# A graph layer on one Trainium2 core: three of eighty gathers as row transfers, and ScalarE's loop work given to VectorE

## The chip, the cores and the metric

The kernel runs on one core of a Trainium2 chip. Its time is the device time in microseconds (us), the median of the executions shown. TensorE (PE) multiplies and transposes, VectorE (DVE) and ScalarE (ACT) work element by element, GpSimd (POOL) makes the indirect gathers, and SyncE (SP) issues transfers. ScalarE can issue transfers too. The engines run side by side, each through its own program in order, and wait for one another by semaphores.

## What is computed

The layer takes 12500 nodes `x` of 64 features and 212500 edges with 64 features each, sorted by their target `dst`:

```python
h = jnp.maximum(_layernorm(x), 0.0)
msg = relu(concatenate([h[src], edge_attr_64], axis=1) @ W_pre + b_pre)
z_sum = segment_sum(msg, dst); deg = segment_sum(ones, dst)
z = z_sum / maximum(deg, 1.0)[:, None]
out = x + where(deg > 0, relu(z @ W_up + b_up) + h, h)
```

## The kernel before

The edges are cut into 415 chunks of 512 and a tail of 20. A chunk is a buffer `comb` of 128 partitions by 4 by 128: in its left half the rows `h[src]`, in its right half the edge features. There are ten such buffers (`RING`), used in turn.

The path of a chunk: SP loads the edge features (L244). POOL fetches the node rows with four indirect gathers of 128 rows each (`gather`, L409). TensorE transposes the four blocks into PSUM (`turn`, L583), ScalarE copies them to SBUF (`chunk`, L497), TensorE multiplies by `W_pre` (L589), VectorE makes the message with a `max` against the bias (L819). VectorE has compared the targets with a counter (`onehot`, L812); TensorE multiplies message by `onehot` (L599), and VectorE adds the window of 64 nodes to the accumulator `acc` (L832), and the degrees likewise (L829, L834). In the programs the steps of neighbouring chunks are interleaved: TensorE transposes chunk n, multiplies n - 1 and sums n - 2; VectorE does `onehot` of n, the message of n - 1 and the adding of n - 2.

The first 15 chunks and the normalization of the nodes, whose result is stored to `h_table` in device memory, stand ahead of the loop. The loop has 40 bodies of ten chunks. POOL may write a buffer when the chunk that used it ten chunks ago has been transposed (`turned`), and SP loads edges by the same rule (L293).

One gather of forty isn't made by POOL: in 39 of the 40 bodies the fourth block of the chunk `ROW_U` is fetched row by row with 128 transfers of 256 bytes, 64 issued by SP and 64 by ScalarE. Each engine loads eight node numbers into registers with one instruction (L229) and issues eight transfers (L233), once behind each of eight chunks (`ROW_AT`); the transfer's address is the node number times the row's size. SP has read the 128 numbers into `row_idx` before (L324). TensorE waits for the rows ahead of the transposition of that chunk (L579 to L581).

In every step of five chunks the nodes of one range of 150 are done. ScalarE copies their sums to `sums` (`stage`, L502), TensorE projects them (L606, L607), VectorE makes the result from the projection, `x` and `h` (`finish`, L840 to L852), and SP stores it (L310) and loads the next parts of `x` and `h` (L301, L302). The indices of five chunks are loaded at a time (L240). Behind the loop stand the tail, two more ranges of nodes, and a way for inputs whose windows don't hold, which isn't taken here.

Of the kernel before, what the change touches and what calls it, by code (L numbers as in the profile page):

```python
# [5 lines left out]
def gnn_kernel(nc, x, src, dst, edge, W_pre, b_pre, W_up, b_up, out):  # L6
# [3 lines left out]
    N, D = x.shape  # L10
# [23 lines left out]
    BODIES = (STEPS - LAG) // 2  # L34
    assert LAG + 2 * BODIES == STEPS
# [5 lines left out]
    ROW_U = 2  # L41
    ROW_K = U + ROW_U
    ROW_J = J - 1
    ROW_HALF = P // 2
    ROW_AT = range(2, 10)
    ROW_CUTS = [q * ROW_HALF // len(ROW_AT) for q in range(len(ROW_AT) + 1)]
    ROW_DONE = 16 * ROW_HALF // 2
    assert all(sum(ROW_CUTS[q + 1] - ROW_CUTS[q] for q in range(h, len(ROW_AT), 2)) * 16 == ROW_DONE for h in range(2))
    assert ROW_K == (FIRST + ROW_U) % RING and ROW_U <= ROW_AT[0]

# [9 lines left out]
    FIN = 150  # L60
    HALF = FIN // 2
    NP = 125
    LOOP_FIN = STEPS - LAG
    EXTRA = (N - LOOP_FIN * FIN) // (2 * NP)
    G_FIN = N // (2 * NP)
    assert LOOP_FIN * FIN + EXTRA * 2 * NP == N and G_FIN * 2 * NP == N and LOOP_FIN == 2 * BODIES
# [20 lines left out]
    src_tiles = src[0:TAIL0].rearrange("(c p j) -> c p j", p=P, j=J)  # L87
    src_steps = src[0:TAIL0].rearrange("(i u p j) -> i p u j", i=STEPS, u=U, p=P)
    edge_chunks = edge[0:TAIL0, :].rearrange("(c p j) f -> c p j f", p=P, j=J)
    x_main = x[0:MAIN, :].rearrange("(p k) f -> p k f", k=NK)  # L90

    h_table = nc.dram_tensor("h_table", [N, D], f32)
    h_main = h_table[0:MAIN, :].rearrange("(p k) f -> p k f", k=NK)

    with ExitStack() as ctx:
# [43 lines left out]
        src_idx = [sb(f"src_idx{k}", [P, U, J], i32) for k in range(2)]  # L139
        row_idx = sb("row_idx", [1, P], i32)  # L140
# [18 lines left out]
        sums = sb("sums", [P, 2, 2, NP])  # L159
        more_sums = [sums, sb("more_sums", [P, 2, 2, NP])]  # L160
        x_part, h_part, res = ([sb(f"{name}{k}", [NP, 2, D]) for k in range(2)] for name in ("x_part", "h_part", "res"))
        xh, upd = sb("xh", [NP, 2, D]), sb("upd", [NP, 2, D])
# [3 lines left out]
        deg_max = sb("deg_max", [NP, 2])  # L166
        deg_inv = sb("deg_inv", [NP, 2])
# [11 lines left out]
        x_in = [sem(f"x_in{g}") for g in range(len(PIECES))]  # L179
        idx_in = [sem(f"idx_in{k}") for k in range(2)]  # L180
# [16 lines left out]
        row_idx_in, row_loads_begun = sem("row_idx_in"), sem("row_loads_begun")  # L197
        act_rows_begun = sem("act_rows_begun")
        rows_by_sp, rows_by_act = ([sem(f"rows_by_{name}{h}") for h in range(2)] for name in ("sp", "act"))
# [22 lines left out]
        def nodes_of(tensor, first, p):  # L222
            return tensor[bass.ds(first, 2 * p), :].rearrange("(s p) f -> p s f", s=2)
# [14 lines left out]
        def _(sp):  # L238
            def load_idx(s, k):
                sp.dma_start(src_idx[k][:, :, :], src_steps[bass.ds(s, 1), :, :, :].rearrange("i p u j -> (i p) u j")  # L240
                             ).then_inc(idx_in[k], 16)
# [10 lines left out]
            load_idx(0, 0)  # L252
# [4 lines left out]
            load_idx(1, 1)  # L257
# [10 lines left out]
            for n in range(2, RAW):  # L268
                load_edges(n, n)
            sp.dma_start(w_up[:, 0:D], W_up).then_inc(weights_in, 16)  # L270
# [15 lines left out]
            def load_next_idx(s, k, uses):  # L286

                sp.wait_ge(h_in[4 + 5 * k], 16 * J * uses)
                sp.sem_inc(idx_loads_begun, 1)
                load_idx(s, k)  # L290
# [5 lines left out]
            load_next_idx(2, 0, 1)  # L296
# [3 lines left out]
            def load_part(f, k):  # L300
                sp.dma_start(x_part[k][0:HALF, :, :], nodes_of(x, f * FIN, HALF)).then_inc(part_in[k], 16)  # L301
                sp.dma_start(h_part[k][0:HALF, :, :], nodes_of(h_table, f * FIN, HALF)).then_inc(part_in[k], 16)  # L302

            def load_next_part(f, k):
                sp.wait_ge(xh_made, f - 1)
                load_part(f, k)

            def store_result(f, k):
                sp.wait_ge(res_ready, f + 1)
                sp.dma_start(nodes_of(out, f * FIN, HALF), res[k][0:HALF, :, :]).then_inc(stored[k], 16)  # L310
# [7 lines left out]
            def load_row_idx(i):  # L318

                if not isinstance(i, int) or i > 1:  # L320
                    for h in range(2):
                        sp.wait_ge(rows_by_act[h], ROW_DONE * (i - 1))
                    sp.sem_inc(row_loads_begun, 1)
                sp.dma_start(row_idx[:, :].unsqueeze(2), src_tiles[bass.ds(RING * i + (FIRST + ROW_U), 1), :, ROW_J:ROW_J + 1],  # L324
                             allow_slow_non_contiguous=True).then_inc(row_idx_in, 16)

            def load_body_edges(i, u, with_rows=True):
                load_next_edges(RING * i + (FIRST + u), (U + u) % RING)
                if with_rows and u in ROW_AT:
                    q = u - ROW_AT[0]  # L330
                    if q == 0:
                        sp.wait_ge(row_idx_in, 16 * i)
                        sp.sem_inc(row_loads_begun, 1)
                    fetch_rows(sp, mybir.EngineType.SP, ROW_CUTS[q], ROW_CUTS[q + 1], rows_by_sp[q % 2])

            for i in range(2):
                load_next_idx(LAG + 2 * i, 1, i + 1)
                if i > 0:
                    load_row_idx(i)
                for u in range(U):  # L340
                    load_body_edges(i, u, i > 0)
                if i == 0:
                    load_more()
                else:
                    load_part(2 * i - 1, 1)
                load_next_idx(LAG + 2 * i + 1, 0, i + 2)
                for u in range(U, RING):
                    load_body_edges(i, u, i > 0)
                if i == 0:
                    load_part(0, 0)  # L350
                else:
                    store_result(0, 0)
                    load_next_part(2, 0)
            with sp.Fori(2, BODIES) as i:
                load_next_idx(2 * i + LAG, 1, i + 1)
                load_row_idx(i)
                for u in range(U):
                    load_body_edges(i, u)
                store_result(2 * i - 3, 1)
                load_next_part(2 * i - 1, 1)  # L360
                load_next_idx(2 * i + (LAG + 1), 0, i + 2)
                for u in range(U, RING):
                    load_body_edges(i, u)
                store_result(2 * i - 2, 0)
                load_next_part(2 * i, 0)
            load_next_part(LOOP_FIN - 1, 1)
            store_result(LOOP_FIN - 3, 1)
# [7 lines left out]
            sp.wait_ge(stored[0], 16 * BODIES)  # L375
            sp.wait_ge(stored[1], 16 * BODIES)
            sp.wait_ge(more_stored, 16 * EXTRA)
            with sp.If(flag > 0):
# [5 lines left out]
                with sp.Fori(0, G_FIN) as b:  # L384
                    sp.dma_start(x_part[0][:, :, :], nodes_of(x, b * 2 * NP, NP)).then_inc(part_in[0], 16)
                    sp.dma_start(h_part[0][:, :, :], nodes_of(h_table, b * 2 * NP, NP)).then_inc(part_in[0], 16)
                    sp.wait_ge(res_ready, b + (LOOP_FIN + 1))
                    sp.dma_start(nodes_of(out, b * 2 * NP, NP), res[0][:, :, :]).then_inc(g_stored, 16)
                    sp.wait_ge(g_stored, 16 * b + 16)
                    sp.sem_inc(g_rounds, 1)  # L390
# [4 lines left out]
        def _(pool):  # L395
# [7 lines left out]
            pool.iota(base_min[:, :], pattern=[[FIN, STEPS]], base=-(LAG - 1) * FIN, channel_multiplier=0  # L403
# [10 lines left out]
            for n in range(RAW):  # L414
                if n % U == 0:
                    pool.wait_ge(idx_in[n // U], 16)
                gather(n, x, src_idx[n // U][:, n % U, :])
            pool.wait_ge(h_stored, 16 * (len(PIECES) + 1))
            pool.wait_ge(idx_in[0], 32)
            for n in range(RAW, FIRST):  # L420
                pool.wait_ge(turned, n - (RING - 1))
                gather(n % RING, h_table, src_idx[0][:, n % U, :])
            def gather_body(i, row_tile):
                pool.wait_ge(idx_in[1], 16 * i + 32)
                for u in range(U):
                    pool.wait_ge(turned, RING * i + (FIRST + u - (RING - 1)))
# [569 lines left out]
```

## Time and profile before

| | |
|---|---|
| median of 3 runs | 2068.89 us (2067.76 to 2069.75) |
| the profiled execution | 2070.14 us, its span 2068.3 us |
| granted TensorE clock, mean | 0.789 |
| transfers | 127.15 MB, 61 GB/s |
| busy share of TensorE, VectorE, ScalarE | 63%, 46%, 15% |

The span goes from the first to the last instruction of the profiled execution; the time also has what lies around it. All times of the trace are counted from the start of the span. Issuing a transfer isn't counted as busy time of an engine; SP's issues are seen in its own timeline, under SPq, and those of ScalarE under ACTq.

### The profile page before, as it was taken

To read this page: it belongs to the slowest core of one execution; us is meant where nothing else is said; L and a number is where in the kernel's file an instruction comes from. 1 tells how busy PE (TensorE), PEld (TensorE's weight loads), DVE (VectorE), ACT (ScalarE), POOL (GpSimd) and SP (SyncE) were. 2 spreads that over 40 slices of the span, in tenths; PEclk is the share of its full clock that TensorE was granted. 3 is DMA by queue.
4 is the path that set the end of the run, shared out by engine and by line. 5 is a ranking of instruction groups with operands and counts; after the bars stand their busy time and mean duration, and the time that the engine had idled before them with its cause. 6 is when DMAs were issued, how large, how long until landed. Compare 5 with 4: busy or idle time off the path is not lost.

```text
span 2068.3 us, 48986 instructions
## 1 busy us (share of the span) xinstructions
PE 1302.7 (63%) x8994; PEld 1233.5 (60%) x8994; DVE 961.3 (46%) x2750; ACT 319.7 (15%) x587; POOL 1550.9 (75%) x1630
## 2 busy tenths in 40 slices
PE   1855656666666666666656565666666666666666
PEld 0855556666565666656656555665656566656566
DVE  7834444444444444444445444444444444444444
ACT  6511111111111111111111111111111111111111
POOL 7777777777777777777777777777777777777774
PEclk9977787787878777787777877778787877787877
DMA  6323223332323232222323222223232322223221
GB/s 177 87 52 58 59 57 59 60 62 57 60 57 59 57 59 60 57 59 57 60 57 60 57 59 58 59 60 62 57 59 57 59 58 59 59 57 60 57 59 30
DMA packets 384518, 127.15 MB, mean 61 GB/s; under 512 B 357185, under 2 KB 357451, under 8 KB 384411
## 3 DMA queue, kind: packets, MB, share of 16 engines
q1 hardware_dynamic: 327598, 73.02, 16.7%
q0 software_dynamic: 51904, 53.23, 13.3%
q10 hardware_dynamic: 4992, 0.65, 0.2%
q8 instruction: 8, 0.13, 0.0%
q14 instruction: 16, 0.13, 0.0%
HBM read 120.32 MB, written 6.40 MB: 61 GB/s over the span
## 4 chain that ended last, share of the span: by engine, by line
SPq 67%; issue 21%; POOL 5%; DVE 2%; PE 2%; ACT 1%; DMA 1%; ACTq 1%; POOLq 0%; DVEq 0%
SPq L233 34%; SPq L229 13%; SPq L244 11%; POOL comb L409 5%; SPq L240 2%; SPq L310 2%; SPq L301 2%; SPq L302 1%; SPq L324 1%; ACT nodes L474 1%; DVE stats L707 1%; PE bank L589 1%; SPq L293 1%; ACTq L233 0%; PE bank L599 0%
## 5 line engine op out<-in xcount | busy, mean ns | idle before, releaser
L409 POOL DMA_INDIRECT comb<-h_table,src_idx x1581 | 1509.1, 955 | 483.9 <-issue 475.0
L589 PE MATMUL bank<-w_pre,comb_t 128*128 128x128 f32 x3320 | 571.5, 327 | 282.7 <-ACT comb_t L497 280.2
L819 DVE TENSOR_TENSOR msg<-bank,b_neg 128x512 f32<-128x512 f32 x415 | 286.3, 690 | 979.7 <-PE bank L589 958.9
L589 PEld LDWEIGHTS bank<-w_pre,comb_t 128*128 128x128 f32 x3320 | 512.0, 235 | 332.2 <-ACT comb_t L497 304.7
L599 PE MATMUL bank<-onehot,msg 128*128 128x64 f32 x3320 | 515.9, 310 | 0.6 <-DVE msg L819 0.6
L599 PEld LDWEIGHTS bank<-onehot,msg 128*128 128x128 f32 x3320 | 510.1, 234 | 1.4 <-DVE msg L819 1.3
L583 PE MATMUL bank<-ident,comb 128*128 128x128 f32 x1660 | 313.8, 323 | 305.3 <-DMA comb<-h_table 289.3
L497 ACT ACTIVATE comb_t<-bank 128x512 f32<-128x512 f32 x415 | 242.0, 593 | 1295.7 <-PE bank L583 790.5
L583 PEld LDWEIGHTS bank<-ident,comb 128*128 128x128 f32 x1660 | 242.4, 183 | 311.5 <-issue 302.2
L829 DVE TENSOR_REDUCE deg_win<-onehot 128x64 f32<-128x256 f32 x415 | 244.9, 590 | 49.9 <-issue 10.7
L812 DVE TENSOR_TENSOR onehot<-iota,rel_cols 128x256 f32<-128x256 f32 x415 | 176.4, 425 | 9.0 <-issue 8.8
L606 PE MATMUL bank<-w_up,sums 128*75 128x65 f32 x324 | 58.7, 274 | 151.0 <-ACT sums L502 151.0
L606 PEld LDWEIGHTS bank<-w_up,sums 128*75 128x75 f32 x324 | 41.3, 173 | 162.6 <-ACT sums L502 159.8
L832 DVE TENSOR_TENSOR acc<-acc,bank 128x64 f32 x415 | 88.7, 214 | 25.9 <-PE bank L599 24.2
L502 ACT ACTIVATE sums<-acc 128x300 f32 (+2 forms) x81 | 37.1, 458 | 408.6 <-DVE acc L834 243.2
L834 DVE TENSOR_TENSOR acc<-acc,deg_win 128x64 f32 x415 | 94.2, 227 | 5.1
L607 PE MATMUL bank<-b_last,sums 128*75 128x65 f32 x324 | 55.2, 264 | 0.0
L409 POOL DMA_INDIRECT comb<-in_x_dram,src_idx x40 | 40.0, 999 | 13.9 <-issue 11.9
L607 PEld LDWEIGHTS bank<-b_last,sums 128*75 128x75 f32 x324 | 43.1, 180 | 0.0
L844 DVE SCALAR_TENSOR_TENSOR upd<-bank,deg_inv 75x128 f32<-75x128 f32 (+1 forms) x82 | 23.5, 287 | 2.8
L848 DVE TENSOR_TENSOR res<-upd,xh 75x128 f32<-75x128 f32 x80 | 23.1, 289 | 2.8
L474 ACT ACTIVATE nodes<-nodes,shift,rstd 128x64 f32<-128x64 f32 x68 | 23.0, 425 | 3.3 <-DVE shift L737 3.3
(96 smaller groups left out, 151.5 us busy)
## 6 DMA issues: line engine op xcount, KB each, us to landing
comb<-in_edge_attr_dram SPq DMA_DIRECT2D x415, 128.0 KB
comb<-h_table ACTq DMA_DIRECT2D x2496, 0.2 KB
comb<-h_table SPq DMA_DIRECT2D x2496, 0.2 KB
comb<-h_table,src_idx POOLq DMA_INDIRECT x1581
x_part<-in_x_dram SPq DMA_DIRECT2D x80, 37.5 KB
h_part<-h_table SPq DMA_DIRECT2D x80, 37.5 KB
out_dram<-res SPq DMA_DIRECT2D x80, 37.5 KB
nodes<-in_x_dram SPq DMA_DIRECT2D x3, 768.0 KB, 10.0
```

The source lines that it names most:

```text
L229: nodes_read = nc.values_load_multi_w_load_instructions(row_idx[0:1, first:past], engines=[kind], min_val=0, max_val=N - 1, skip_runtime_b ...
L233: eng.dma_start(comb[ROW_K][p:p + 1, ROW_J, 0:D], h_table[bass.ds(node, 1), :]).then_inc(landed, 16)
L244: sp.dma_start(comb[k][:, :, D:F], edge_chunks[bass.ds(n, 1), :, :, :].rearrange("c p j f -> (c p) j f")).then_inc(edge_in[k], 16)
L409: pool.indirect_dma_start(out=comb[k][:, j, 0:D], out_offset=None, in_=table[:, :], in_offset=bass.IndirectOffsetOnAxis(ap=index[:, j:j + ...
L497: act.activation(comb_t[k % 2][:, :, :], ps_t[k % 2][:, :].rearrange("p (j e) -> p j e", j=J), ACT.Copy).then_inc(evacuated, 1)
L583: last = pe.transpose(ps_t[k % 2][:, j * P:(j + 1) * P], comb[k][:, j, :], ident[:, :])
L589: last = pe.matmul(ps_m[k % 2][:, j * F:(j + 1) * F], comb_t[k % 2][:, j, :], w_pre[:, :], start=True, stop=True)
L599: last = pe.matmul(ps_w[k % 2][:, 0:WIN], msg[k % 2][:, j, :], onehot[k % U][:, j, :], start=(j == 0), stop=(j == J - 1))
L606: pe.matmul(o, sums[:, 0, q, 0:p], w_up[:, :], start=True, stop=False)
L812: dve.tensor_tensor(onehot[k % U][:, :, :], iota[:, 0:WIN].unsqueeze(1).broadcast_to([P, J, WIN]), rel.unsqueeze(2).broadcast_to([P, J, WI ...
L819: dve.tensor_tensor(msg[k % 2][:, :, :], ps_m[k % 2][:, :].rearrange("p (j f) -> p j f", j=J), b_neg[:, :].unsqueeze(1).broadcast_to([P, J ...
L829: dve.tensor_reduce(deg_win[:, :], onehot[k % U][:, :, :].rearrange("p j w -> p w j"), AX.X, ALU.add).then_inc(deg_summed, 1)
```

## The change

The loop gets bodies of 20 chunks, 20 of them. In 19 of them three gathers of eighty are replaced by row transfers, those of the chunks 3, 10 and 17 of the body (fourth block each). Of the 128 rows of a tile SP issues 52 and ScalarE 76. The places of the rows in `h_table` are made once, ahead of the loop, as byte offsets (node times 256, on VectorE) and stored to a table in device memory; SP reads the 128 offsets of a tile into `row_at` for each. The table `h_table` is addressed as bytes. Up to 28 offsets are loaded into registers by one call. SP spreads its 52 rows over the six or seven chunks up to the next tile, behind each chunk's edges; ScalarE issues its 76 in one go as soon as the buffer is free.

ScalarE does nothing else in the loop: the copies of the transposed chunks and the staging of sums are VectorE's. ScalarE still copies the first 15 chunks and stages the two last ranges. Results are made for 300 nodes in every second step instead of 150 in each, with four groups of 75 rows in one instruction. Indices are loaded for ten chunks at a time.

```diff
-    ROW_U = 2
-    ROW_K = U + ROW_U
+    ROW_U = (3, 10, 17)
+    ROW_TILES = len(ROW_U)
     ROW_J = J - 1
-    ROW_HALF = P // 2
-    ROW_AT = range(2, 10)
+    ROW_SP = 52
+    ROW_LOAD = 28
...
-        def fetch_rows(eng, kind, first, past, landed):
-            nodes_read = nc.values_load_multi_w_load_instructions(
-                row_idx[0:1, first:past], engines=[kind], min_val=0, max_val=N - 1,
+        def load_offsets(kind, r, first, past):
+            offsets = nc.values_load_multi_w_load_instructions(
+                row_at[r][0:1, first:past], engines=[kind], min_val=0, max_val=(N - 1) * D * 4,
                 skip_runtime_bounds_check_because="the sources are nodes")[1]
-            for p, node in zip(range(first, past), nodes_read):
-                eng.dma_start(comb[ROW_K][p:p + 1, ROW_J, 0:D], h_table[bass.ds(node, 1), :]).then_inc(landed, 16)
+            return dict(zip(range(first, past), offsets))
+
+        def fetch_rows(eng, offsets, r, first, past, landed):
+            slot = (U + ROW_U[r]) % RING
+            for p in range(first, past):
+                eng.dma_start(comb[slot][p:p + 1, ROW_J, 0:D].bitcast(mybir.dt.uint8),
+                              h_bytes[bass.ds(offsets[p], D * 4)].rearrange("(a b) -> a b", a=1)).then_inc(landed, 16)
...
+            def load_rows_at(i, r):
...
+                    sp.wait_ge(rows_by_sp[r], ROW_BY_SP * (i - 1))
+                    sp.sem_inc(sp_rows_begun, 1)
+                    sp.wait_ge(rows_by_act[r], ROW_BY_ACT * (i - 1))
+                    sp.sem_inc(sp_rows_begun, 1)
+                sp.dma_start(row_at[r][:, :], row_table[bass.ds(i, 1), r * P:(r + 1) * P]).then_inc(row_at_in[r], 16)
...
+            def rows_part(i, u):
+                r, first, past, loaded = SP_PARTS[u]
...
+                    if first == 0:
+                        sp.wait_ge(row_at_in[r], 16 * of)
+                        sp.sem_inc(sp_rows_begun, 1)
+                    if loaded:
+                        offsets.update(load_offsets(mybir.EngineType.SP, r, first, loaded))
+                    fetch_rows(sp, offsets, r, first, past, rows_by_sp[r])
...
+            def gather_body(i, with_rows):
+                for t in range(SB):
+                    k = t // 2
+                    if t % 2 == 0:
+                        pool.wait_ge(idx_in[k], 16 * i + 16)
+                    for u in range(t * U, (t + 1) * U):
+                        pool.wait_ge(turned, SC * i + (FIRST + u - (RING - 1)))
+                        gather((U + u) % RING, h_table, src_idx[k][:, u % (2 * U), :],
+                               ROW_J if with_rows and u in ROW_U else J)
...
+            def fetch_tile(i, r):
+
+                act.wait_ge(turned, SC * i + (FIRST + ROW_U[r] - RING + 1))
+                act.sem_inc(act_rows_begun, 1)
+                act.wait_ge(row_at_in[r], 16 * i)
+                act.sem_inc(act_rows_begun, 1)
+                for first in range(ROW_SP, P, ROW_LOAD):
+                    past = min(first + ROW_LOAD, P)
+                    offsets = load_offsets(mybir.EngineType.Activation, r, first, past)
+                    fetch_rows(act, offsets, r, first, past, rows_by_act[r])
...
-            with act.Fori(0, BODIES - 1) as i:
-                body(i, True)
-            body(BODIES - 1, False)
+            with act.Fori(1, BODIES) as i:
+                for r in range(ROW_TILES):
+                    fetch_tile(i, r)
...
+            dve.wait_ge(row_src_in, 16)
+            dve.tensor_scalar(row_off[:, :, :], row_src[:, :, ROW_J::J], float(D * 4), None, ALU.mult
+                              ).then_inc(row_off_made, 1)
...
+            def evacuate(n, k):
+                dve.wait_ge(turned, n + 1)
+                dve.wait_ge(multiplied, n - 1)
+                dve.tensor_copy(comb_t[k % 2][:, :, :], ps_t[k % 2][:, :].rearrange("p (j e) -> p j e", j=J)
+                                ).then_inc(evacuated, 1)
...
+            def stage(f, n):
+
+                own = acc[:, :, bass.ds(f * FIN, FIN)].rearrange("q c (s p) -> q c s p", s=FS)
+                dve.wait_ge(added, n)
+                dve.wait_ge(deg_added, n)
+                dve.tensor_copy(groups_of_sums(sums, FP, FS), own).then_inc(staged, 1)
...
+            def body(i):
+                for u in range(SC):
+                    n, k = SC * i + (FIRST + u), FIRST + u
                     one_hot(n, k)
+                    evacuate(n, k)
+                    if u % (2 * U) == U + 2:
+                        stage(2 * i + u // (2 * U), n - 2)
                     message(n - 1, k - 1)
                     add_window(n - 2, k - 2)
-                    if u % U == 4:
-                        finish(2 * i + u // U, u // U, 1 if first else i + 1)
...
+                    if u % (2 * U) == U + 4:
+                        finish(2 * i + u // (2 * U), u // (2 * U), i + 1)
```

## Rows read from the trace of the kernel before

**Rows 1.** The page, busy us by engine (share of the span), number of instructions.

```profile
PE 1302.7 (63%) x8994; PEld 1233.5 (60%) x8994; DVE 961.3 (46%) x2750; ACT 319.7 (15%) x587; POOL 1550.9 (75%) x1630
```

**Rows 2.** Groups by line: gathers, busy, mean ns, then idle before and why.

```profile
L409 POOL DMA_INDIRECT comb<-h_table,src_idx x1581 | 1509.1, 955 | 483.9 <-issue 475.0 <-PE bank L583 7.0 <-DMA src_idx<-in_src_dram 2.0
```

**Rows 3.** Busy us and counts in a window: PE, PEld, DVE, ACT, POOL, then clock.

```profile
200.00:2000.00 1800.00, 1150.26 (x7912) 1089.00 (x7911) 811.72 (x2213) 239.46 (x439) 1363.77 (x1431) 0.78 0.29 59
```

**Rows 4.** Waits of SP's queue: us in total, times, longest.

```profile
SPq L289 <- DMA comb<-h_table,src_idx: 25.8, 4, 16.6
...
SPq L244 <- PE bank L583: 24.6, 11, 5.2
```

**Rows 5.** Timeline of SP's queue over one body: start us, us, what.

```profile
999.98 0.62 SPq L324 DMA_DIRECT2D row_idx<-in_src_dram  x1
...
1000.86 2.18 SPq L244 DMA_DIRECT2D comb<-in_edge_attr_dram  x3
...
1007.81 0.55 SPq L244 DMA_DIRECT2D comb<-in_edge_attr_dram  x1
...
1009.57 3.13 SPq L233 DMA_DIRECT2D comb<-h_table  x8
...
1049.04 0.61 SPq L324 DMA_DIRECT2D row_idx<-in_src_dram  x1
```

**Rows 6.** Waits by engine: TensorE's transposition for transferred rows.

```profile
PE bank L583 <- DMA comb<-h_table: 289.3, 38, 12.1
```

**Rows 7.** Single lines: ns min/median/max of each instruction.

```profile
L233 ACTq DMA_DIRECT2D comb<-h_table x2496: 213/213/634, 113.7 to 2017.8; - x192
...
L233 SPq FUSED_REGOPS  x2496: 37/37/51, 114.6 to 2027.7; - x192
...
L233 SPq DMA_DIRECT2D comb<-h_table x2496: 219/225/311, 114.8 to 2027.8; - x192
...
L229 ACTq TENSOR_LOAD <-row_idx x312: 710/721/939, 112.8 to 2013.9; - x156
...
L229 SPq TENSOR_LOAD <-row_idx x312: 702/969/1021, 113.2 to 2023.8; - x156
...
L374 SPq TENSOR_LOAD <-n_outside x1: 558/558/558, 2065.8 to 2065.8; - x1
...
L544 ACTq TENSOR_LOAD <-n_outside x1: 467/467/467, 2060.1 to 2060.1; - x1
```

**Rows 8.** Timeline, ScalarE's issue of eight rows.

```profile
1007.40 3.09 ACTq L233 DMA_DIRECT2D comb<-h_table  x8
```

**Rows 9.** Groups by line: a message, copies from PSUM on ScalarE and VectorE.

```profile
L819 DVE TENSOR_TENSOR msg<-bank,b_neg 128x512 f32<-128x512 f32 x415 | 286.3, 690 | 979.7 <-PE bank L589 958.9 <-issue 18.8
...
L497 ACT ACTIVATE comb_t<-bank 128x512 f32<-128x512 f32 x415 | 242.0, 593 | 1295.7 <-PE bank L583 790.5 <-issue 425.8 <-PE bank L589 79.4
...
L798 DVE COPY rel_cols<-bank 128x415 f32<-128x415 f32 x4 | 2.1, 590 | 0.0
```

**Rows 10.** Timeline, three gathers and VectorE's instructions at their starts.

```profile
12.55 1.67 DVE L769 TENSOR_SCALAR acc<-acc,base_f 83x512 f32<-83x512 int32 x4 [0.17 <-DVE base_f L765]
...
12.70 1.25 POOL L409 DMA_INDIRECT comb<-in_x_dram,src_idx  x1 [0.30 <-issue]
...
34.81 1.59 DVE L798 COPY rel_cols<-bank 128x415 f32<-128x415 f32 x3
...
35.52 0.95 POOL L409 DMA_INDIRECT comb<-in_x_dram,src_idx  x1 [0.30 <-issue]
...
385.46 0.43 DVE L812 TENSOR_TENSOR onehot<-iota,rel_cols 128x256 f32<-128x256 f32 x1
...
385.56 1.14 POOL L409 DMA_INDIRECT comb<-h_table,src_idx  x1 [0.30 <-issue]
```

**Rows 11.** Queues of instructions (packets, MB), the last gather's us to landing.

```profile
q14 instruction: 16, 0.13, 0.0%
...
tail_comb<-h_table,tail_src POOLq DMA_INDIRECT x1, 2.1
```

More of the change, by code:

```diff
@@ L33, in gnn_kernel, with row_parts @@
     FIRST = LAG * U
-    BODIES = (STEPS - LAG) // 2
-    assert LAG + 2 * BODIES == STEPS
+    SB = 4
+    SC = SB * U
+    BODIES = (STEPS - LAG) // SB
+    assert LAG + SB * BODIES == STEPS and SC % RING == 0 and LAG % 2 == 1 and SB % 2 == 0
     MIDDLE = BODIES // 2
     PAIRS = RAW // 2
-    ROW_U = 2
-    ROW_K = U + ROW_U
+    ROW_U = (3, 10, 17)
+    ROW_TILES = len(ROW_U)
     ROW_J = J - 1
-    ROW_HALF = P // 2
-    ROW_AT = range(2, 10)
[L46 to L49, printed above, removed]
+    ROW_SP = 52
+    ROW_LOAD = 28
+    ROW_BY_SP, ROW_BY_ACT = 16 * ROW_SP, 16 * (P - ROW_SP)
+    def row_parts(first, past):
+        parts = {}
+        for r, (u, to) in enumerate(zip(ROW_U, ROW_U[1:] + (ROW_U[0] + SC,))):
+            cuts = [first + 4 * (q * ((past - first) // 4) // (to - u)) for q in range(to - u + 1)]
+            loaded = first
+            for q in range(to - u):
+                at, end = (u + q) % SC, None
+                if cuts[q] == loaded:
+                    most = min(to - u, q + SC - at)
+                    loaded = end = max(c for c in cuts[q + 1:most + 1] if c - cuts[q] <= ROW_LOAD)
+                parts[at] = (r, cuts[q], cuts[q + 1], end)
+        return parts
+    SP_PARTS = row_parts(0, ROW_SP)
+    assert len(SP_PARTS) == SC and all((U + u) % RING not in (U - 1, RING - 1) for u in ROW_U)
     NK = N // P
@@ L138, in gnn_kernel @@
         comb = [sb(f"comb{k}", [P, J, F]) for k in range(RING)]
-        src_idx = [sb(f"src_idx{k}", [P, U, J], i32) for k in range(2)]
-        row_idx = sb("row_idx", [1, P], i32)
+        first_idx = sb("first_idx", [P, LAG, U, J], i32)
+        src_idx = [sb(f"src_idx{k}", [P, 2 * U, J], i32) for k in range(2)]
+        row_src = sb("row_src", [BODIES, ROW_TILES, CHUNK], i32)
+        row_off = sb("row_off", [BODIES, ROW_TILES, P], i32)
+        row_at = [sb(f"row_at{r}", [1, P], i32) for r in range(ROW_TILES)]
         onehot = [sb(f"onehot{k}", [P, J, WIN]) for k in range(U)]
@@ L179, in gnn_kernel @@
         x_in = [sem(f"x_in{g}") for g in range(len(PIECES))]
+        first_idx_in = [sem(f"first_idx_in{s}") for s in range(LAG)]
         idx_in = [sem(f"idx_in{k}") for k in range(2)]
@@ L309, in store_result @@
                 sp.wait_ge(res_ready, f + 1)
-                sp.dma_start(nodes_of(out, f * FIN, HALF), res[k][0:HALF, :, :]).then_inc(stored[k], 16)
+                sp.dma_start(nodes_of(out, f * FIN, FP, FS), groups(res[k], FP, FS)).then_inc(stored[k], 16)
             def load_more():
@@ L327, in load_body_edges @@
[L327 to L353, printed above, removed]
@@ new lines, in load_body @@
+            def load_body(i):
+                first = isinstance(i, int) and i == 0
+                for t in range(SB):
+                    if t % 2 == 0:
+                        load_next_idx(SB // 2 * i + t // 2, t // 2)
+                    for u in range(t * U, (t + 1) * U):
+                        if not first:
+                            for r in range(ROW_TILES):
+                                if u == max(ROW_U[r] - 4, 0):
+                                    load_rows_at(i, r)
+                        load_next_edges(SC * i + (FIRST + u), (U + u) % RING)
+                        rows_part(i, u)
+                    if t == 0 and first:
+                        load_more()
+                    elif t == 0:
+                        store_result(2 * i - 2, 0)
+                        load_next_part(2 * i - 1, 1)
+                    elif t == 2:
+                        if not first:
+                            store_result(2 * i - 1, 1)
+                        load_next_part(2 * i, 0)
@@ L366, in _ @@
+            load_body(0)
+            sp.wait_ge(row_table_stored, 16)
+            load_body(1)
+            with sp.Fori(2, BODIES) as i:
+                load_body(i)
+            for u in range(ROW_U[0]):
+                rows_part(BODIES, u)
             load_next_part(LOOP_FIN - 1, 1)
-            store_result(LOOP_FIN - 3, 1)
             store_result(LOOP_FIN - 2, 0)
@@ L570, in _, with turn @@
                 last.then_inc(rel_turned, 1)
-            def turn(n, k, uses, bodies=0):
+            def turn(n, k, uses, tiles=None):
                 pe.wait_ge(edge_in[k], 16 * uses)
-                if isinstance(bodies, int) and bodies == 0:
-                    pe.wait_ge(h_in[k], 16 * J * uses)
-                else:
-                    pe.wait_ge(h_in[k], 16 * (J - 1) * bodies + 16 * J * 2)
-                    for h in range(2):
-                        pe.wait_ge(rows_by_sp[h], ROW_DONE * bodies)
-                        pe.wait_ge(rows_by_act[h], ROW_DONE * bodies)
+                pe.wait_ge(h_in[k], 16 * J * uses if tiles is None else 16 * tiles)
                 for j in range(J):
@@ L601, in sum_window, with project @@
                 last.then_inc(summed, 1)
-            def project(p, sums=sums, ps=ps_f):
-                for q in range(2):
+            def project(p, s, sums=sums, ps=ps_f):
+                own = groups_of_sums(sums, p, s)
+                for q in range(s):
                     o = ps[0:p, q * C:(q + 1) * C]
-                    pe.matmul(o, sums[:, 0, q, 0:p], w_up[:, :], start=True, stop=False)
-                    last = pe.matmul(o, sums[:, 1, q, 0:p], b_last[:, :], start=False, stop=True)
+                    pe.matmul(o, own[:, 0, q, :], w_up[:, :], start=True, stop=False)
+                    last = pe.matmul(o, own[:, 1, q, :], b_last[:, :], start=False, stop=True)
                 last.then_inc(projected, 1)
```

209 lines of the change are left out of this document (100 added, 109 removed).

## Prediction

> **What bounds the kernel now.** The page's busy times come first: GpSimd (POOL) works 75% of the span, more than any other engine [rows 1]. A busy share alone doesn't say that it bounds, so the groups of instructions come next: the 1581 gathers from `h_table` take 955 ns each, and of the 483.9 us of idle time ahead of them 475.0 is "issue", waiting for nothing [rows 2]. Only 7.0 us are a wait for TensorE. A window over the steady loop says the same in a count: 1431 gathers in 1800 us, one per 1.258 us, the 0.95 us of the gather and 0.30 of issue [rows 3]. In the loop POOL hardly ever waits for data, and the time is close to the number of gathers times 1.258 us.
>
> The reader must not stop there, because a second queue is full. The two largest waits of SyncE's queue (SP's) make 50 us of 2068 [rows 4]. From one load of `row_idx` to the next pass 49.06 us, and 39 gathers at 1.258 take 49.06 too [rows 3, 5]. SP issues without a pause: two issuers are equally full, and a change that relieves one must not load the other.
>
> TensorE waits 38 times, once a body, for the transferred rows, 289.3 us together [rows 6]. Those waits cost nothing today: ten buffers stand between POOL and TensorE, and POOL doesn't feel them.
>
> **POOL's gathers.** There are 415 chunks of four gathers, 1660. Before, 39 bodies of ten chunks leave one out: 1621, which is the 1581 of [rows 2] and the 40 that the first ten chunks make from `x`. After, 19 bodies of twenty chunks leave three out: 1603. That is 18 fewer, 18 x 1.258 = **22.6 us off**, if POOL stays the bound. Its period per twenty chunks goes from 78 x 1.258 = 98.1 to 77 x 1.258 = 96.9 us; this is the allowance of everyone else.
>
> **SP.** A row transfer now is a register operation (37 ns), a short move and the DMA issue (225) [rows 7]. Eight of them take 3.13 us from the first issue to the end of the last, so one step is (3.13 - 0.225) / 7 = 0.415 us [rows 5]. The byte offsets are made ahead and the table is read as bytes, so the register operation should go, with its gap. Beside the issue and the operation 0.415 holds 0.153 us, for the move and three gaps; I take a quarter of it, 0.04, for the gap: 0.337 us. 156 rows: 52.6 us. The offsets are loaded up to 28 at a time. The trace has loads of 8 (969 ns) and of 1 (558) [rows 7], so 59 ns for one more register, 2.03 us for 26: six loads with their gaps, 12.4. Three edge loads in a row take 2.18 us, (2.18 - 0.55) / 2 = 0.82 each [rows 5], twenty are 16.4. What is left of a body of 49.06 (less 64 x 0.415, 8 x 1.01, 10 x 0.82) is 6.2 us for indices, results and the loop; a body of twenty chunks has the same number of index and result transfers, as each now serves ten chunks and 300 nodes, and two more `row_at` loads of some 0.8: 7.8. The sum is **89.2 us against 96.9**. SP changes from full to 92%. Bounds: with the register operation left in, 101.4; with offsets loaded by eights, 97.0. I take 89.2, because both savings can be read in the diff.
>
> **ScalarE.** Eight rows take 3.09 us [rows 8], (3.09 - 0.213) / 7 = 0.411 a row, 0.333 without the register operation; 228 are 75.9. Nine loads at 0.467 us for one register and 0.036 for each further [rows 7] are 12.5, some waits 1: 89.4, under 96.9. Tile by tile: 76 rows take about 30 us, and a buffer is free for the ten chunks, 48 us, between its old and its new use, so rows shouldn't be late and the waits of rows 6 should shrink, which gains nothing.
>
> **VectorE.** 400 copies of a transposed chunk move to it. ScalarE needs 593 ns for one; VectorE's copy of 415 columns from PSUM takes 590, its `max` over 512 columns 690 [rows 9]; I take 0.65. VectorE is busy 811.7 of 1800 us, 2.2 us of a chunk's 4.9 [rows 3], and 2.9 afterwards. In its program the copy stands ahead of the wait for the multiplication, behind which the message is queued; TensorE multiplies the previous chunk meanwhile, whose copy was made one step before. Cost on the path: nothing while the gathers pace the loop; without that cover 0.65 us a chunk at most. Half as many result steps of double width cost about what they did.
>
> **What VectorE does to the gathers.** A gather that starts at 385.56 while `onehot` (two operands in SBUF) runs takes 1.14 us, and one that meets the conversion of `acc` in place takes 1.25; one that starts inside copies from PSUM takes 0.95, the usual time [rows 10]. So the copies of transposes are costed at nothing, and the 40 stage copies, from SBUF to SBUF, at up to 0.3 us each, 12 us; I take one in three to meet a gather's start, for a tenth of a microsecond each: 1 us, an estimate. The Trainium skill (SBUF — State Buffer, Who interferes with whom) says that a VectorE copy with both sides in SBUF can take the port pair that GpSimd uses, and that the loser waits for the whole instruction, while an instruction with at most one SBUF input and no two-port mode doesn't contend. By that rule every stage copy that comes first would hold a gather for its whole length, which the 12 us cover; no run shown has such a copy beside a gather, and the 1.25 of the conversion in place agrees in direction.
>
> **Ends.** After the last gather the chain runs through one wide result step and the last copy on VectorE: some 0.8 us more: `onehot` takes 0.43 us for 256 columns [rows 10], so 0.2 for the 128 more of each of three result instructions, and 0.1 for the copy. Ahead of the loop the offsets are made and stored while POOL has buffers to fill: nothing.
>
> **Sum**: -22.6 + 1 + 0.8 = -20.8. The profiled execution took 2070.14 us, with a span of 2068.3, and would take 2049.3. The median of the runs shown, 2068.89, is 1.25 lower: **2048.1 us**.
>
> **Rival 1, the address arithmetic stays on SP (slower).** If a byte offset still costs the register operation, SP needs 101.4 us for twenty chunks, and it decides from 98.1 on (from 96.9 on it eats the gain). For: SP is full today, and each row costs 0.078 us more. Against: the only multiplications there are by the row's size, which is made ahead. Time: 19 x (101.4 - 98.1) + 1.3 (a first body with 80 gathers instead of 79) = 64 above 2068.9: **2133**.
>
> **Rival 2, VectorE's copies lengthen the gathers (slower).** If a copy from PSUM blocks a gather as `onehot` does, a copy of 0.65 us meets a start in 0.65 / 1.258 = 52% of the cases, for 1.14 - 0.95 = 0.2 us each [rows 10]: 0.10 us x 400 = 41, **2089**. It decides from a lengthening of 0.05 us a chunk, which eats the gain. For: one hit of 1.14 against 0.95. Against: the gather at 35.52 among three such copies. The same would come of `onehot` falling into step with the gathers.
>
> **Rival 3, long loop bodies are read again.** SP's and ScalarE's bodies grow to some 450 instructions. Before, 16 packets of instructions on one queue in the whole span [rows 11] show that loops aren't read again. If each return cost SP four reads of 2.1 us (the last gather's time to landing [rows 11]), SP comes to 97.6 and most of the gain goes: **2061**, (97.6 - 96.9) x 19 above the forecast, the same if ScalarE is later still. The Trainium skill (Runtime: NRT & Kernel Launch, Instruction fetch mechanics) says that an engine other than TensorE keeps two blocks of 256 instructions and that a branch out of them stalls for a fetch. By that rule SP's and ScalarE's returns would stall; nothing in this trace shows one.
>
> **How the numbers follow.** The forecast 0.74, rival 1 0.10, rival 2 0.09, rival 3 0.07. What this measurement can tell from no change is 0.2%, 4 us. Faster: the forecast, less a little for a bad sum, and part of rival 3: 0.76; same 0.07; slower 0.17. The forecast's own range is 2040 (a mean gather 5 ns below its 955 [rows 2]) to 2060 (every stage copy hits). Rival 3 and half of rival 2's way bring it to 2038 to 2072.
>
> **What would show it.** Right: 1603 gathers at 1.25 to 1.26 us with "issue" ahead of them; no register operation ahead of SP's row issues, and SP with waits for `turned`; few waits of TensorE for rows. Wrong: gathers with idle time that ends on TensorE (SP or ScalarE late), a mean gather above 0.97 us (rival 2), or instruction packets in the hundreds (rival 3).

## The result, and the profile after

The changed kernel takes **2048.2 us**, the median of 4 runs (2046.8 to 2049.1), beside 2069.1 for the kernel before on the same chip: a ratio of 0.990, 95% interval 0.9886 to 0.9914. That is 1.0% faster; the forecast was 2048.1. The profiled execution took 2046.8 us with a span of 2045.0.

The page of the kernel after, its busy times, instruction queues and chain:

```profile
PE 1404.3 (69%) x8994; PEld 1355.5 (66%) x8994; DVE 1211.8 (59%) x2991; ACT 57.6 (3%) x107; POOL 1533.8 (75%) x1612
...
q14 instruction: 305, 2.50, 0.4%
...
POOL 67%; issue 22%; PE 3%; DMA 3%; DVE 2%; POOLq 1%; ACT 1%; DVEq 0%; SPq 0%; ACTq 0%
```

POOL still carries the chain that ended last. Against [rows 1] the copies show as VectorE's 250 us more and ScalarE's 262 less. Against [rows 11] the queue of instructions moved 305 packets instead of 16; more on this below.

Groups by line of the kernel after: the gathers and the copies that are new on VectorE.

```profile
L460 POOL DMA_INDIRECT comb<-h_table,src_idx x1543 | 1472.3, 954 | 470.9 <-issue 460.5 <-PE bank L623 10.4
...
L873 DVE COPY comb_t<-bank 128x512 f32<-128x512 f32 x400 | 275.9, 690 | 448.7 <-PE bank L623 435.6 <-issue 11.4
...
L915 DVE COPY sums<-acc 128x600 f32 (+1 forms) x40 | 20.0, 500 | 0.0
```

The gathers answer to [rows 2]: 1543, with 20 from `first_idx` and 40 from `x` 1603, at the same mean to a nanosecond, with "issue" ahead of them. The steady window says the same as [rows 3]: 1430 gathers in 1800 us, 1431 before. Nothing in the loop became faster; there is less of it.

```profile
200.00:2000.00 1800.00, 1254.22 (x8018) 1212.26 (x8018) 1052.84 (x2465) 0.00 (x0) 1363.68 (x1430) 0.76 0.31 61
```

The waits of TensorE over the whole span, and of SP's queue over the loop (200 to 1980 us):

```profile
PE bank L623 <- DMA comb<-h_table,src_idx: 565.5, 314, 4.2
```

```profile
SPq L287 <- PE bank L623: 107.2, 97, 8.9
```

The 38 waits for transferred rows of [rows 6] are gone; TensorE now waits for gathers, a little at a time, which is what a kernel bound by gathers looks like. SP, full before [rows 4, 5], waits for free buffers: 107.2 us in 18.4 bodies of 96.9 us, 5.8 a body, so it is occupied for 91.1. Its timeline shows eight rows in 2.50 us where [rows 5] had 3.13:

```profile
1005.47 2.50 SPq L272 DMA_DIRECT2D comb<-h_table  x8
```

### The profile page after: what moved, and what is told of

Same layout as the page of the kernel before. It is cut to its first block, busy times and chain, and to the rows that moved or that the text cites. A ratio compares the mean times of both kernels' runs of the same rounds, so it can differ in the third digit from the quotient of the medians.

```text
span 2045.0 us, 46743 instructions
## 1 busy us (share of the span) xinstructions
PE 1404.3 (69%) x8994; PEld 1355.5 (66%) x8994; DVE 1211.8 (59%) x2991; ACT 57.6 (3%) x107; POOL 1533.8 (75%) x1612
## 4 chain that ended last, share of the span: by engine, by line
POOL 67%; issue 22%; PE 3%; DMA 3%; DVE 2%; POOLq 1%; ACT 1%; DVEq 0%; SPq 0%; ACTq 0%
POOL comb L460 67%; DMA comb<-h_table,src_idx 3%; PE bank L623 1%; PE bank L629 1%; ACT nodes L525 1%; PE bank L639 1%; DVE stats L758 1%; POOLq L480 1%; POOLq L458 0%; DMA nodes<-in_x_dram 0%; PE bank L647 0%; PE bank L648 0%; DVE nodes L768 0%; DVE e_stats L758 0%; DVE acc L820 0%
## 5 line engine op out<-in xcount | busy, mean ns | idle before, releaser
L460 POOL DMA_INDIRECT comb<-h_table,src_idx x1543 | 1472.3, 954 | 470.9 <-issue 460.5
L623 PE MATMUL bank<-ident,comb 128*128 128x128 f32 x1660 | 343.4, 343 | 580.2 <-DMA comb<-h_table,src_idx 565.5
L629 PE MATMUL bank<-w_pre,comb_t 128*128 128x128 f32 x3320 | 616.5, 348 | 30.2 <-ACT comb_t L548 27.0
L629 PEld LDWEIGHTS bank<-w_pre,comb_t 128*128 128x128 f32 x3320 | 575.3, 260 | 33.1 <-issue 25.1
L639 PEld LDWEIGHTS bank<-onehot,msg 128*128 128x128 f32 x3320 | 553.7, 252 | 1.9 <-DVE msg L879 1.8
L639 PE MATMUL bank<-onehot,msg 128*128 128x64 f32 x3320 | 550.5, 325 | 1.4 <-DVE msg L879 1.4
L873 DVE COPY comb_t<-bank 128x512 f32<-128x512 f32 x400 | 275.9, 690 | 448.7 <-PE bank L623 435.6
L460 POOL DMA_INDIRECT comb<-in_x_dram,first_idx x40 | 40.1, 1002 | 13.9 <-issue 11.9
L460 POOL DMA_INDIRECT comb<-h_table,first_idx x20 | 19.6, 978 | 7.5 <-issue 4.9
L515 ACT ACTIVATE acc<-zeros 128x2257 f32<-128x2257 f32 (+4 forms) x10 | 23.0, 2311 | 0.0
```

The source lines that it names most:

```text
L460: pool.indirect_dma_start(out=comb[k][:, j, 0:D], out_offset=None, in_=table[:, :], in_offset=bass.IndirectOffsetOnAxis(ap=index[:, j:j + ...
L623: last = pe.transpose(ps_t[k % 2][:, j * P:(j + 1) * P], comb[k][:, j, :], ident[:, :])
L629: last = pe.matmul(ps_m[k % 2][:, j * F:(j + 1) * F], comb_t[k % 2][:, j, :], w_pre[:, :], start=True, stop=True)
L639: last = pe.matmul(ps_w[k % 2][:, 0:WIN], msg[k % 2][:, j, :], onehot[k % U][:, j, :], start=(j == 0), stop=(j == J - 1))
L873: dve.tensor_copy(comb_t[k % 2][:, :, :], ps_t[k % 2][:, :].rearrange("p (j e) -> p j e", j=J)).then_inc(evacuated, 1)
```

## The experiments

The theory: the time is the number of gathers times their step, as long as SP and ScalarE each get through twenty chunks in 96.9 us; and gathers grow longer only where VectorE holds them by way of SBUF.

**1. Is it the number of gathers?** The kernel after with two tiles by rows in twenty chunks, at its chunks 3 and 10; the rows of each are still spread over seven chunks.

```diff
-    ROW_U = (3, 10, 17)
+    ROW_U = (3, 10)
...
```

> The kernel after, with two tiles by rows in twenty chunks instead of three: nineteen gathers more, 1622, one more than the kernel before makes; all else of the change stays. Theory (the time is the number of gathers times 1.259 us and what lies around the loop): 19 x 1.259 = 24 us more, 2072 within 3. Rival (the gain came from the copies and results that left ScalarE and SP, and the gathers only follow): 2048 to 2055.

Measured: 2080.0 us (2078.8 to 2082.7), ratio to before 1.0059, interval 1.0042 to 1.0076. The direction is the theory's, and 8 us more than it said. The nineteen gathers are 24 of the 32 us. The rest is in their length: gathers over 1.0 us went from 95 to 141, and what they take beyond the usual 0.944 from 17.8 to 27.4 us, 9.6 more. Number and length together give 33.5, and the span of the profiled execution grew by 34.3 (2079.3 less 2045.0). The group of gathers has the length in its mean, 960 ns:

```profile
L462 POOL DMA_INDIRECT comb<-h_table,src_idx x1562 | 1500.2, 960 | 476.5 <-issue 475.3 <-PE bank L625 1.2
```

So the count is the main term, and the second is how often VectorE's instructions meet a gather's start: long gathers that end some 0.82 us behind an `onehot` went from 62 to 96, and what they lose from 11.8 to 20.9 us. That this kernel is slower than before (1622 gathers against 1621, with all copies moved) says that moving the work off ScalarE and SP brought no gain by itself.

**2. The copies alone.** The kernel before, with VectorE copying the transposes; ScalarE only waits where it copied.

```diff
 # ScalarE, body
-                    chunk(RING * i + (FIRST + u), FIRST + u)
+                    act.wait_ge(turned, RING * i + (FIRST + u + 1))
...
 # VectorE, body
                     one_hot(n, k)
+                    evacuate(n, k)
                     message(n - 1, k - 1)
```

> The kernel before, with only the copies of the transposes moved from ScalarE to VectorE; rows, stage copies, gathers and bodies stay (ScalarE waits for the transpose where it copied it). Theory: the 1621 gathers and SP's full queue pace it as before, and a copy out of PSUM on VectorE doesn't lengthen a gather: 2069 within 5 us. Rival (each copy meets a gather's start half the time and lengthens it by 0.2 us): 0.10 us x 400 more, 2105 to 2115, with a mean gather near 0.98 us.

Measured: 2069.2 us, ratio 1.0006, interval 0.9997 to 1.0015. The theory holds, rival 2 falls: the mean gather is 953 ns, no longer than in [rows 2].

```profile
L409 POOL DMA_INDIRECT comb<-h_table,src_idx x1581 | 1507.1, 953 | 484.4 <-issue 471.5 <-PE bank L584 10.7 <-DMA src_idx<-in_src_dram 2.2
```

**3. The register operation back on SP.** SP's part of the offsets are node numbers again; ScalarE keeps bytes.

```diff
             for p in range(first, past):
+                if p < ROW_SP:
+                    eng.dma_start(comb[slot][p:p + 1, ROW_J, 0:D], h_table[bass.ds(offsets[p], 1), :]).then_inc(landed, 16)
+                    continue
...
```

> The kernel after, but SP's 52 offsets of a tile are node numbers again, so each of its row issues needs the register operation that the change took away; ScalarE keeps its byte offsets. Theory (the gathers pace the loop, and each other issuer has 96.9 us for twenty chunks): SP's waits for `turned` in the trace after come to 6 to 10 us for twenty chunks, 156 register operations at 0.078 to 0.09 us add 12 to 14, so SP is over its allowance by 2 to 8 us and the time goes to 2085 to 2200; the prediction's own sum (101.4 us) says 2133. Rival (SP has room that the sum overlooks, or the operation hides behind the DMA issue): no more than 1 us per twenty chunks, 2046 to 2060.

Measured: 2159.7 us, ratio 1.044, interval 1.0426 to 1.0458. The single lines of this kernel show the operation of [rows 7] again; a wait of TensorE for rows follows, and POOL waits 55.0 us for TensorE, 10.4 in the kernel after, and 52.9 for its indices.

```profile
L273 SPq FUSED_REGOPS  x2964: 37/37/51, 159.1 to 2133.7; - x198
```

```profile
PE bank L626 <- DMA comb<-h_table: 694.0, 51, 18.5
```

```profile
L463 POOL DMA_INDIRECT comb<-h_table,src_idx x1543 | 1473.4, 955 | 567.5 <-issue 459.6 <-PE bank L626 55.0 <-DMA src_idx<-in_src_dram 52.9
```

The waits of POOL begin at 768 us: until then the ten buffers cover SP's lag. From there to the end POOL waits every 52.3 us, so twenty chunks take 104.5 us. That is 13.4 above the 91.1 of the kernel after, for 156 rows: 0.086 us a row. The steps between SP's row issues give nearly the same, 0.080 (0.424 us on average against 0.344). An operation of 37 ns, with its gap, decides whether the change gains 21 us or loses some 91.

**4. Four rows from SP to ScalarE.** `ROW_SP` is 48 instead of 52.

> The kernel after, with four rows of each tile moved from SP to ScalarE (48 and 80 instead of 52 and 76). Theory from the trace after (ScalarE waits only some 1 us of 96.9 for twenty chunks, because its loads of offsets and the return of its loop were underrated): twelve rows more at 0.334 us are 4 us, ScalarE is over its allowance by 3 us, 19 x 3 = 57: 2090 to 2110. Rival (the prediction's sum for ScalarE, 89.4 us, holds): 93.4 is still under 96.9, 2048 within 4.

Measured: 2104.3 us (2100.9 to 2107.1), ratio 1.017, interval 1.0153 to 1.0187. The theory's number is met; the prediction's sum for ScalarE falls. Twelve rows more for ScalarE in twenty chunks cost 56 us, more than twice the gain. Where the 89.4 us were short shows in the kernel after, in ScalarE's timeline of 28 rows, its loads of offsets, and one return of its loop:

```profile
1004.93 9.33 ACTq L272 DMA_DIRECT2D comb<-h_table  x28
```

```profile
L264 ACTq TENSOR_LOAD <-row_at x171: 1528/1909/2197, 156.2 to 2000.2; - x171
```

```profile
L578 ACTq COMPARE_BRANCH  x1: 50/50/50, 1034.0 to 1034.0; - x1
L578 ACTq FUSED_REGOPS  x1: 44/44/44, 1036.7 to 1036.7; - x1
```

A row is (9.33 - 0.21) / 27 = 0.338 us; over the whole loop 0.335, as predicted, 76.4 for 228. The nine loads average 1.845 us, 16.6 together, where 12.5 was the estimate. From the branch to the loop's next instruction pass 2.7 us here, 2.5 by the median. With some 0.3 of small gaps that is 95.8 of 96.9. Between the instructions of ScalarE's loop the trace leaves 0.7 us a body for waits, so the room is one per cent or less, not eight.

**5 and 6. Which copies hold a gather?** One idle copy of 128x436 more per chunk on VectorE, from a PSUM bank or from SBUF, to a buffer in SBUF that nothing reads.

```diff
...
+                    dve.wait_ge(spare_done, n - FIRST + 1)
+                    dve.tensor_copy(spare, bank[7][:, 0:GN - WIN]).then_inc(spare_done, 1)   # spare_psum
+                    dve.tensor_copy(spare, iota[:, WIN:GN]).then_inc(spare_done, 1)          # spare_sbuf
                     one_hot(n, k)
```

> The kernel after, with one idle copy more for every chunk on VectorE, 128x436 from a PSUM bank to a buffer in SBUF that nothing reads, ahead of `onehot`. Theory (an operation of VectorE that reads at most one operand, from PSUM, doesn't lengthen a gather; VectorE has room, 1053 of 1800 us busy): 2048 within 6 us, and 80 to 110 gathers over 1.0 us. Rival (any longer VectorE program lengthens gathers, or VectorE is near its limit): 2070 or more.

> The same idle copy of 128x436, but from one buffer in SBUF to another. Theory (a copy with both sides in SBUF holds a gather that starts while it runs, as the stage copies seem to: 7 of the long gathers of the trace after start in one of the 40): a copy of some 0.4 us meets a start in 0.4 / 1.258 = 32% of the cases at random and holds it by 0.2 us or so, 400 x 0.32 x 0.2 = 26 us, so 2060 to 2090, with over 150 long gathers. Rival (only operations with two operands in SBUF hold gathers): as the copy from PSUM, 2048 within 6.

Measured: from PSUM **2046.9 us** (ratio 0.990, interval 0.9883 to 0.9916), with 107 long gathers; from SBUF **2074.0 us** (1.0031, 1.0017 to 1.0046), with 259 and 27.8 us more lost in them. The copy from PSUM even takes longer, 605 ns to 401. The 27.8 us aren't all the idle copies' own: 63 long gathers end some 0.82 us behind one and lose 9.3 us, but those that end so behind `onehot` went from 62 to 145, and from 11.8 to 27.9 us. That the expected 26 us came is luck in part; what a copy does to a gather that meets it is read from the gathers themselves. Timeline of the kernel after, a gather that starts in `onehot`:

```profile
267.27 0.42 DVE L866 TENSOR_TENSOR onehot<-iota,rel_cols 128x256 f32<-128x256 f32 x1
267.40 1.10 POOL L460 DMA_INDIRECT comb<-h_table,src_idx  x1 [0.30 <-issue]
```

Timeline of the kernel with the copy from PSUM, then of the one from SBUF, each a gather that starts some 0.1 us into the copy:

```profile
211.96 0.61 DVE L950 COPY more_sums<-bank 128x436 f32<-128x436 f32 x1
212.05 0.94 POOL L460 DMA_INDIRECT comb<-h_table,src_idx  x1 [0.30 <-issue]
```

```profile
446.20 0.38 DVE L950 COPY more_sums<-iota 128x436 f32<-128x436 f32 x1
446.31 1.08 POOL L460 DMA_INDIRECT comb<-h_table,src_idx  x1 [0.30 <-issue]
```

Counted in the traces from 200 us on, over gathers that start at least 20 ns into an instruction with at least 250 ns of it to go (long: over 1.0 us):

| instruction at the gather's start (kernel) | gathers | long | mean ns |
|---|---|---|---|
| `onehot`, two operands in SBUF (after) | 33 | 31 | 1122 |
| stage copy, SBUF to SBUF (after) | 8 | 8 | 1159 |
| idle copy, SBUF to SBUF | 45 | 42 | 1120 |
| idle copy, PSUM to SBUF | 99 | 1 | 948 |
| sum over `onehot`, one operand in SBUF (after) | 119 | 0 | 943 |
| `onehot`, one operand in PSUM (experiment 7) | 49 | 0 | 943 |

In the kernel after, gathers held by `onehot` or a stage copy end 812 to 822 ns after that instruction ends. Of its usual 944 ns, a gather can thus spend the first 125 or so beside the holder; the rest begins when the holder is done. The Trainium skill (SBUF — State Buffer, Who interferes with whom) states that the loser of the shared port pair waits for the whole instruction, that a two-port copy takes part in this, as does an instruction with two SBUF inputs against a GpSimd instruction that reads SBUF, and that a reduction doesn't: all three agree with the table.

**7. Take the holder away.** The row of numbers that `onehot` is compared with is kept in PSUM bank 7; two small uses of that bank go to bank 6.

```diff
+            iota_ps = bank[7][:, 256:256 + WIN]
+            step(dve.tensor_copy(iota_ps, iota[:, 0:WIN]))
...
-                                  iota[:, 0:WIN].unsqueeze(1).broadcast_to([P, J, WIN]),
+                                  iota_ps.unsqueeze(1).broadcast_to([P, J, WIN]),
```

> The kernel after, with the row of numbers that `onehot` is compared with held in a PSUM bank, so that `onehot` reads one operand from SBUF and one from PSUM; two small other uses of that bank go to another. Theory (the gathers that take over 1.0 us are those that start while a VectorE operation with two operands in SBUF runs, `onehot` above all; 95 of 1603 in the trace after, 17.8 us together): most of them go, the time falls by 8 to 17 us, 2031 to 2040. Rival (long gathers come from something else, such as any VectorE traffic in SBUF or the rings): the count of long gathers stays at 80 to 110 and the time at 2048 within 4.

Measured: **2035.7 us** (2034.3 to 2037.7, 5 runs), ratio 0.9847, interval 0.9833 to 0.986. The long gathers went from 95 to 32 and their loss from 17.8 to 6.0 us. This version beats both kernels, and its `onehot` takes 417 ns, as before. The gathers' group, and a gather that starts 0.15 us into the new `onehot`:

```profile
L460 POOL DMA_INDIRECT comb<-h_table,src_idx x1543 | 1460.2, 946 | 471.0 <-issue 459.4 <-PE bank L623 11.6
```

```profile
227.62 0.42 DVE L868 TENSOR_TENSOR onehot<-bank,rel_cols 128x256 f32<-128x256 f32 x1
227.77 0.94 POOL L460 DMA_INDIRECT comb<-h_table,src_idx  x1 [0.30 <-issue]
```

**8. The same edit in the kernel before.**

> The kernel before, with the row of numbers for `onehot` in a PSUM bank, as in iota_psum. Theory (before, SP's queue is as full as GpSimd's: 49.06 us of issues for ten chunks against 39 gathers at 1.258): the long gathers go from 109 to 20 to 45, but the time stays at 2069, at most 4 us below, and the gathers' idle time grows by what the long ones lost, 10 to 13 us. Rival (SP has room before): the same gain as in the kernel after, 12 us, 2057.

Measured: 2064.6 us, ratio 0.9984, interval 0.9975 to 0.9993. Here the long gathers fell to 17 (20 to 45 expected) and the gathers lost only 2.9 us in them, but 3 us of 15.5 arrive. So SP was full before, as the prediction read it. Where the gain went was not as expected: the gathers' idle time stayed at 483.9, with a mean of 945 ns.

```profile
L409 POOL DMA_INDIRECT comb<-h_table,src_idx x1581 | 1493.8, 945 | 483.9 <-issue 468.5 <-PE bank L583 10.4 <-DMA src_idx<-in_src_dram 5.0
```

Their last one simply comes early, and the end after it grows. The last gather of this kernel, then that of the kernel before:

```profile
2033.22 0.90 POOL L437 DMA_INDIRECT tail_comb<-h_table,tail_src  x1 [0.30 <-issue]
```

```profile
2048.91 0.89 POOL L437 DMA_INDIRECT tail_comb<-h_table,tail_src  x1 [0.30 <-issue]
```

From its start to the end of the span are 2063.3 - 2033.2 = 30.1 us, against 2068.3 - 2048.9 = 19.4. Ten buffers let POOL run ahead of a full SP; the debt is paid after the last gather.

**9. Experiment 7 with four rows of each tile moved to SP** (`ROW_SP` 56).

> iota_psum with four rows of each tile moved from ScalarE to SP (56 and 72). In iota_psum ScalarE waits for a tile in 2 of 18 bodies, some 8 us in all, so it is nearly at its limit, but no wait of TensorE or GpSimd ends on a row. Theory (ScalarE doesn't decide yet): 2035.7 within 2.5. Rival (ScalarE already holds up some tiles): 2 to 6 us less, 2030 to 2033.

Measured: 2039.8 us (2037.8 to 2041.2), ratio 0.9866, interval 0.9851 to 0.9881: 4 us slower than experiment 7, which neither side expected. Both looked at ScalarE. SP's share grew by more than its rows: 56 offsets in the parts of the program take more loads, 152 in the single lines where 114 were, two more a body.

```profile
L264 SPq TENSOR_LOAD <-row_at x152: 967/1830/2124, 155.6 to 2001.0; - x152
```

```profile
2012.69 0.90 POOL L488 DMA_INDIRECT tail_comb<-h_table,tail_src  x1 [0.30 <-issue]
```

With 12 rows of 0.344 us (4.1) and two loads more (eight take 13.4 us where six took 11.5) SP comes to some 97; in the trace its bodies follow each other every 98.0 us without a wait, over 96.4 (77 gathers at the 1.252 of experiment 7). Again the end pays: 2037.4 - 2012.7 = 24.7 us after the last gather, against 18.7 (2045.0 less 2026.3 in the kernel after). TensorE waits for rows again:

```profile
PE bank L623 <- DMA comb<-h_table: 269.9, 27, 15.3
```

Of the three splits tried, 52 and 76 is the one that fits both queues. Whether ScalarE held up tiles in experiment 7 stays open, as SP decided here.

## Why the prediction was right, and where its steps were not

**POOL's term** (-22.6) held. From the hundred-and-first gather to the last regular one the loop took 1913.8 us before and 1891.6 after, 22.2 less, at a mean step of 1.259 us in both; experiment 1 put one piece back and took 24 us of its 32 from the count.

**The stage copies** (+1) came to more per hit and fewer hits: 8 gathers plainly inside one, 0.21 us each, 1.7 us. The sum over all long gathers didn't grow (18.4 before, 17.8 after), because `onehot` met fewer starts. **The ends** (+0.8) came out 0.7 below in the stretch after the last gather. Both are under what the runs can tell. That the sum came to within 0.1 us of the time is luck: the four executions spread over 2.3 us, and POOL's term and the ends missed by 0.4 and 1.5 us in opposite directions.

**SP** was put at 89.2 us and is occupied 91.1; the missing part is the return of the loop, 2.5 us where a body before took 0.26. The register operation is gone, as read from the diff: a row is 0.344 on average over the loop (0.325 in the eight rows shown) against the 0.337 worked out.

**ScalarE** is the step that failed, though not the forecast: "Nine loads at 0.467 us for one register and 0.036 for each further [rows 7] are 12.5, some waits 1: 89.4". Loads of up to 28 average 1.845, not 1.4 us, and the return costs 2.5. The extrapolation went from loads of one and eight to loads of up to 28 with ScalarE's own slope; SP's slope of 59 ns, applied to SP, gave 2.03 for 26 and was near its 1.9. The room of 7.5 us is 1 or less, and experiment 4 shows that with four rows more a tile the change would have lost. That the forecast held in spite of this step is luck: ScalarE's sum was 6 to 7 us short, and 7.5 would have reached the gathers' pace.

**VectorE's copy** takes 0.69 us, not 0.65, and is hidden: VectorE waits 435.6 us for the transposes. Ruled out as a cost by experiment 2.

**Rival 1** was untrue in its condition and underpriced: experiment 3 gave 2159.7, not 2133. SP took 104.5 us and not 101.4, because the return adds to its sum and a row costs 0.080 to 0.086 us more (0.078 estimated). By the rival's own formula 104.5 would give 2192; until 768 us the ten buffers covered the lag.

**Rival 2** fell in experiments 2 and 5. Its last sentence, that `onehot` may fall into step with the gathers, is a real effect: 9 of the 10 us beyond the count in experiment 1, and 16 of the 27.8 with the idle copy from SBUF.

**Rival 3** is half true: the bodies are read again, at a price of 2.3 us a return on SP and ScalarE, not 8.4. The 305 packets of instructions, named in advance as a sign against the forecast, came with a forecast that held; they fit returns that fetch (with two tiles, where ScalarE's return is short, the queue moved 194), and don't say that the fetch is on the path. It hides in SP's 5.8 us of waits, and on ScalarE it takes most of the room that there was.

## What to carry to other kernels

Count the pace-setter's units first, then add up each queue that must keep pace, with loop returns and register loads in the sum; here one was at 94% and another at 99% of the period. Four rows a tile more for ScalarE cost 56 us, more than twice the gain; four more for SP cost 4 us in the kernel of experiment 7. When a queue falls behind, look at the time after the last unit of work and not only at waits, since buffers carry the lag to the end. Beside GpSimd's gathers, let VectorE's long instructions read at most one operand from SBUF, and count long copies from SBUF to SBUF as holders too: putting one operand of `onehot` in PSUM cost nothing and gave 12 us here. In the kernel before, where SP's queue was full, it gave 3.

## What the runs showed of the hardware that was not expected

**Loop returns.** From a loop's branch to its next instruction, medians over the loop: bodies of 240 (ScalarE, before), 275 (SP, before) and 319 instructions (ScalarE, two tiles) return in 0.19 to 0.26 us; bodies of 324 (SP, two tiles), 344 (VectorE), 436 (SP) and 477 (ScalarE) in 2.5 to 3.2. ScalarE with two tiles beside the 2.7 us above:

```profile
L580 ACTq COMPARE_BRANCH  x1: 45/45/45, 1011.8 to 1011.8; - x1
L580 ACTq FUSED_REGOPS  x1: 44/44/44, 1012.0 to 1012.0; - x1
```

The Trainium skill (Runtime: NRT & Kernel Launch, Instruction fetch mechanics) says that a branch to a target outside two blocks of 256 instructions stalls for a fetch; the trace agrees in kind, with 0.2 us for the shorter bodies and some 2.5 for the longer. That the longer ones leave two blocks isn't shown, and the place of the step, between 319 and 324 on different engines, was not tried further.

**How a held gather behaves.** It isn't slowed in proportion: met at its start, it ends some 0.82 us after its holder, be that `onehot` or a copy from SBUF to SBUF. Such a copy, but not `onehot`, also holds it at its end. In the kernel after, three stage copies started in the first 0.52 us of a gather, past its start, and ran on beyond 0.845 us of it; the three gathers ended 117 to 120 ns behind the copy. With the idle copy from SBUF it was 22 of 22, at 116 to 120 ns. Of 19 gathers that `onehot` met in the same way in the kernel after, none took over 0.96 us. One of the three, with its stage copy:

```profile
1436.96 1.10 POOL L460 DMA_INDIRECT comb<-h_table,src_idx  x1 [0.30 <-issue]
```

```profile
1437.48 0.46 DVE L915 COPY sums<-acc 128x600 f32 x1
```

And a gather holds the copy: the six stage copies of the kernel after that started 0.53 to 0.77 us into a gather ended 1.238 to 1.240 us after its start, and took 0.50 to 0.68 us instead of 0.46.

**TensorE's busy time** rose from 1302.7 to 1404.3 us for the same 8994 matmuls. The gathers hardly wait for it (10.4 us of their idle time end on it), and no run was made to explain it.
